# Projecting the second attention's values during the search for the peak of silu * up, and moving the large loads to another queue

**Trace summary.** One profiled execution on the slowest core, in us unless ns is written; L12 is line 12 of the kernel. 1 busy time (PEld: TensorE's weight loads), 2 busy tenths in 40 slices (PEclk: granted clock), 3 DMA queues, 4 the chain that ended last, 5 costly groups with the idle time before them and its releaser, 6 DMA issues. The chain is left out here.

```text
span 4117.9 us, 51878 instructions
## 1 busy us (share of the span) xinstructions
PE 3640.8 (88%) x18748; PEld 2543.4 (62%) x18748; DVE 2403.7 (58%) x4263; ACT 1570.6 (38%) x2591; POOL 1514.8 (37%) x1317
## 2 busy tenths in 40 slices
PE   6999999995699998069869999999977999999998
PEld 3444444442588877058745555555536899889997
DVE  4666666664555687866556677666636333333332
ACT  2444444442233675931123343334431233233331
POOL 2556565654211691000033344333314232333331
PEclk8999999996899999589979999999987999999999
DMA  3333333322355673565433333233344234433322
GB/s 121 86 109 96 90 94 102 110 82 82 113 176 175 208 243 138 189 227 164 146 101 81 111 98 105 80 104 103 90 162 148 54 87 95 95 80 89 90 54 26
DMA packets 226223, 474.43 MB, mean 115 GB/s; under 512 B 43184, under 2 KB 61488, under 8 KB 220720
## 3 DMA queue, kind: packets, MB, share of 16 engines
q1 hardware_dynamic: 194224, 378.83, 30.3%
q0 software_dynamic: 17920, 41.95, 5.7%
q10 hardware_dynamic: 13824, 50.34, 3.0%
HBM read 246.04 MB, written 132.12 MB: 92 GB/s over the span
## 5 line engine op out<-in xcount | busy, mean ns | idle before, releaser
L417 ACT ACTIVATE a_probs<-a_pst 128x512 f32<-128x512 f32 (+3 forms) x1024 | 462.6, 503 | 994.3 <-PE a_pst L936 523.4
L673 DVE TENSOR_REDUCE a_negmax<-a_pa 128x2 f32<-128x1024 f32 x256 | 313.8, 1226 | 257.9 <-PE a_pa L919 257.4
L936 PE MATMUL a_pst<-a_q_stack,a_k_stack 97*128 97x512 f32 (+3 forms) x1024 | 377.6, 431 | 34.5 <-issue 22.0
L670 DVE CUSTOM_DVE_ANT_0 a_pa<-a_pa,a_mask_row 128x384 f32<-128x384 f32 (+2 forms) x512 | 225.4, 482 | 266.9 <-PE a_pa L919 266.4
L548 POOL TENSOR_TENSOR a_acc<-a_acc,a_probs 128x512 f32<-128x512 f32 x256 | 321.4, 1288 | 147.4 <-ACT a_probs L417 147.4
L936 PEld LDWEIGHTS a_pst<-a_q_stack,a_k_stack 97*128 97x128 f32 x1024 | 184.7, 195 | 266.4 <-ACT a_probs L417 163.5
L2491 PE MATMUL e_ph<-e_xt_hi,e_w_hi 128*128 128x320 f32 x1024 | 317.6, 310 | 1.5 <-issue 1.5
L2491 PE MATMUL e_ph<-e_xt_lo,e_w_hi 128*128 128x320 f32 x1024 | 317.4, 310 | 0.0
L2491 PE MATMUL e_ph<-e_xt_hi,e_w_lo 128*128 128x320 f32 x1024 | 317.3, 310 | 0.0
L2144 POOL DMA_INDIRECT out<-e_out,e_target_i x80 | 127.1, 1588 | 480.1 <-DVE e_out L2389 315.7
L2410 DVE TENSOR_TENSOR e_g_lo<-e_g,e_g_hi 128x640 fp32r<-128x640 f32 x128 | 106.1, 829 | 332.4 <-ACT e_g_hi L2238 332.4
(11 more groups left out here) (276 smaller groups left out, 9024.0 us busy)
## 6 DMA issues: line engine op xcount, KB each, us to landing
b_raw<-up_raw SPq DMA_DIRECT2D x96, 512.0 KB, 4.4
a_q_stack<-a_qk_hi SPq DMA_DIRECT2D x512, 64.0 KB, 2.0
a_k_stack<-a_qk_hi SPq DMA_DIRECT2D x512, 64.0 KB, 2.0
e_raw<-in_w SPq DMA_DIRECT2D x16, 2048.0 KB, 9.4
gate_raw<-f_out ACTq DMA_DIRECT2D x48, 512.0 KB, 2.6
f_work<-gate_raw SPq DMA_DIRECT2D x96, 256.0 KB, 4.5
up_raw<-f_out ACTq DMA_DIRECT2D x48, 512.0 KB, 4.3
a_ctx_raw<-in_ctx_t SPq DMA_DIRECT2D x16, 1024.0 KB, 8.0
```

Source lines behind the costliest of these rows:

```text
L417: act.activation(probs[:, k % 2, j, 0:(q1 - q0) * P], pst[:, n % NS, q0 * P:q1 * P], ACT.Exp, scale=SCALE).then_inc(s_exp, 1)
L670: dve.tensor_tensor_reduce(tile, tile, mask_row[:, PW - (k1 - k0) * P:PW], 1.0, -3.0e38, ALU.add, ALU.max, negmax[:, j + u, q:q + 1]).then ...
L673: dve.tensor_reduce(negmax[:, j:j + 2, q:q + 1], pa[:], AX.X, ALU.max).then_inc(s_max, 1)
L936: mm = pe.matmul(out[:, q0 * P:q1 * P], k_stack[0:NR, y % 2, j, k * P:(k + 1) * P], q_stack[0:NR, y % 2, j, q0 * P:q1 * P], start=True, st ...
```

**Starting point.**

- median time of three runs: 4116.81 us
- time of the profiled execution, its span: 4119.7 us, 4117.9 us
- busy: TensorE, VectorE, ScalarE, GpSimd: 88%, 58%, 38%, 37%
- loop of the first attention: about 60 to 960 us
- search for the peak, first to last magnitude on ScalarE: 1647.4 to 1768.6 us
- last down projections: to about 2045 us
- second attention's first transposes: from 2071.6 us
- loop of the second attention: about 2150 to 3010 us
- L1771, ScalarE: magnitude of silu, x44: 1043 ns each
- L1764, ScalarE: sigmoid, x24: 1135 ns each
- L1834, VectorE: conversion of up, x48: 747 ns each
- L1097 and L1814, VectorE: sigmoid and silu to integers, x24 each: 690 and 1280 ns

**Reference program.**

```python
x = x + jnp.tanh(g_xattn[0]) * _L0_xattn_ref(_layernorm(x), ctx_1024, ctx_1024, ...)  # 16 heads of 32, no mask
x = x + jnp.tanh(g_ffn[0]) * _L0_ffn_ref(_layernorm(x), w_gate, w_up, w_down)          # 512 -> 1536 -> 512
x = x + jnp.tanh(g_xattn[1]) * _L1_xattn_ref(_layernorm(x), ctx_1024, ctx_1024, ...)  # rope, causal, window 256
x = x + jnp.tanh(g_ffn[1]) * _L1_ffn_ref(_layernorm(x), router_w, router_b, w1, b1, w2, b2)  # 8 experts, top 2

# in both attentions the keys and values come from the context, which no block changes:
q, k, v = proj(query, Wq, bq), proj(key, Wk, bk), proj(value, Wv, bv)
probs = softmax(q @ k.T * Dh ** -0.5)          # rope on q and k, and the mask, in the second only
out = (probs @ v) @ Wo.T + bo

# the first MLP rounds every tensor with ONE scale, taken from the peak over the whole tensor:
def act_qdq(x):
    qmax = 2.0 ** 15 - 1.0
    scale = jnp.maximum(jnp.max(jnp.abs(x)) / qmax, 1e-12)
    return jnp.clip(jnp.round(x / scale), -qmax - 1.0, qmax) * scale
up, gate = act_qdq(x @ w_up.T), act_qdq(x @ w_gate.T)
sig = fixed_qdq_u16(jax.nn.sigmoid(gate))
gate = act_qdq(gate * sig)                     # silu
o = act_qdq(gate * up)                         # its scale needs the peak of silu * up
return o @ lpbq_dequant(w_down).T
```

**Modification.** The second attention's values are no longer projected in its loop. The MLP's back projects them while it searches for the peak: 32 tiles of 4 plain fp32 matmuls, without halves, on the context's and the weight's fp32 values; ScalarE copies each out of PSUM (spread over pairs 5 to 47) and issues its store to a scratch tensor of 8 MB. The context is loaded there in 16 halves of 512 KB, the weight in one load of 1 MB ahead of the gate's. RARE goes from 12 to 5, so VectorE alone does 9 pairs of 48, where it did 4. The second attention loads a sequence's values (1 MB) instead, has two buffers for them, and neither loads nor splits their weight. In both attentions the loads of x and context for sequence b + 2 (1 MB each) go from SyncE's queue, where they stood between the stacks of queries and keys and the row of maxima, to ScalarE's.

```diff
+    loaded = v_in is not None
+    NV, NW = (2, 2) if loaded else (1, 3)
...
-            if g == 0 and k in (1, 2):
+            if not loaded and g == 0 and k in (1, 2):
                 tiles.append(("v", b * ST + 1 + k))
...
-            if g == 3 and k >= 2 and ahead:
+            if not loaded and g == 3 and k >= 2 and ahead:
...
+            def load_v(b):
+                if b == 1:
+                    sp.wait_ge(s_w_lo[K], 1)
+                sp.dma_start(v_sb[:, b % 2], v_in[b].rearrange("t p d -> p t d")).then_inc(s_v_in[b % 2], 16)
...
             to_stack(0)
+            if loaded:
+                load_v(0)
             load_ctx(1)
             load_x(1)
             maximum_rows(0)
+            if loaded:
+                load_v(1)
...
                         load_residual(o + 1)
-                    if g == 3 and b + 2 < B:
-                        load_x(b + 2)
-                        load_ctx(b + 2)
                     if y + 1 < NY:
                         maximum_rows(y + 1)
...
+            def load_values(b):
+                act.wait_ge(s_pv, (b - 1) * G * ST)
+                act.dma_start(v_sb[:, b % 2], v_in[b].rearrange("t p d -> p t d")).then_inc(s_v_in[b % 2], 16)
+
+            def load_ahead(b):
+
+                act.wait_ge(s_t, b * ST)
+                act.dma_start(x_tile[:], x_in[b].rearrange("(t p) d -> p t d", p=P)).then_inc(s_x_in, 16)
+                act.wait_ge(s_ctx_lo, b * DT)
+                act.dma_start(ctx_raw[:], ctx_t[b]).then_inc(s_ctx_in, 16)
...
+                        if loaded and (g, k) == (1, 0) and 1 <= b < B - 1:
+                            load_values(b + 1)
+                        if (g, k) == (3, 0) and b + 2 < B:
+                            load_ahead(b + 2)
...
+                    if loaded and g == 0 and k == 0:
+                        pe.wait_ge(s_v_in[b % 2], (b // 2 + 1) * 16)
+                    if not loaded and g == 0:
...
-        RARE = 12
+        RARE = 5
+        NVT = B * ST
...
+        OUT = [5 + m * 42 // (NVT - 1) for m in range(NVT)]
...
+            def load_context(h):
+
+                if h >= 4:
+                    sp.wait_ge(s_pv, 2 * h - 6)
+                sp.dma_start(c_half[h % 4], ctx_t[h // 2][:, :, h % 2 * 2 * P:(h % 2 + 1) * 2 * P]).then_inc(s_ctx[h % 4], 16)
...
             for n in range(NR):
                 load(n)
+            sp.dma_start(wv[:], wv_in).then_inc(s_wv, 16)
+            load_context(0)
             sp.dma_start(gate_col[:], gate).then_inc(s_gate, 16)
             for n in range(NR, NPAIR + NR):
                 load(n)
+                for h in range(1, NVT // 2):
+
+                    if n == (NR + h if h < 4 else OUT[2 * h - 7] + NR):
+                        load_context(h)
...
+            def values_out(m):
+                act.wait_ge(s_pv, m + 1)
+                if m >= 2:
+                    act.wait_ge(s_v_store[m % 2], m // 2 * 16)
+                act.activation(v_new[:, m % 2, :], pv[:, m % 4, :], ACT.Copy).then_inc(s_v_new, 1)
+
+            def store_values(m):
+                act.wait_ge(s_v_new, m + 1)
+                act.dma_start(v_out[m // ST, m % ST], v_new[:, m % 2, :]).then_inc(s_v_store[m % 2], 16)
...
+                for m in range(NVT):
+                    if OUT[m] == n:
+                        if m:
+                            store_values(m - 1)
+                        values_out(m)
+            store_values(NVT - 1)
...
+            for m in range(NVT):
+                if m == 0:
+                    pe.wait_ge(s_wv, 16)
+                pe.wait_ge(s_ctx[m // 2 % 4], (m // 8 + 1) * 16)
+                if m >= 4:
+                    pe.wait_ge(s_v_new, m - 3)
+                for d in range(DT):
+                    mm = pe.matmul(pv[:, m % 4, :], c_half[m // 2 % 4][:, d, m % 2 * P:(m % 2 + 1) * P], wv[:, d, :],
+                                   start=(d == 0), stop=(d == DT - 1))
+                mm.then_inc(s_pv, 1)
```

More of the change, by code:

```diff
@@ L53, in f32, with attention @@
     return ap.bitcast(F32)
-def attention(nc, layer, x_in, x_out, h_out, hmax_out, ctx_t, w_in, cols, bo_in, gate, consts):
+def attention(nc, layer, x_in, x_out, h_out, hmax_out, ctx_t, v_in, w_in, cols, bo_in, gate, consts):
     rope = masked = layer == 1
+    loaded = v_in is not None
+    NV, NW = (2, 2) if loaded else (1, 3)
     presum = not masked
@@ L87, in attention @@
         sem = stage_semaphores(nc, ctx, tag)
-        w_hi = sb("w_hi", [P, 3, DT, D], F32R)
-        w_lo = sb("w_lo", [P, 3, DT, D], F32R)
+        w_hi = sb("w_hi", [P, NW, DT, D], F32R)
+        w_lo = sb("w_lo", [P, NW, DT, D], F32R)
         wo = sb("wo", [P, DT, D])
@@ L103, in attention @@
         k_stack = sb("k_stack", [P, 2, HG, S], F32R)
-        v_sb = sb("v_sb", [P, ST, D])
+        v_sb = sb("v_sb", [P, NV, ST, D])
         probs = sb("probs", [P, 2, HG, PW])
@@ L187, in attention @@
         s_v_out = sem("s_v_out")
+        s_v_in = [sem("s_v_in0"), sem("s_v_in1")]
         s_stack = [sem("s_stack0"), sem("s_stack1")]
@@ L240, in attention @@
         SWAP = [(i + HD // 2) % HD for i in range(HD)]
-        raw_of = [att[:, 0:DT, :], v_sb[:],
+        raw_of = [att[:, 0:DT, :], v_sb[:, NV - 1],
                   probs[:].rearrange("p a j q -> p (a j q)")[:, 0:DT * D].rearrange("p (d q) -> p d q", d=DT)]
@@ L257, in fillers @@
                 tiles.append(("o", (b - 1) * ST + O_STEPS.index((g, k))))
-            if g == 3 and k >= 2 and ahead:
+            if not loaded and g == 3 and k >= 2 and ahead:
                 tiles.append(("v", (b + 1) * ST + k - 2))
             return tiles
-        order = [("t", t) for t in range(ST)] + [("qk", n) for n in range(4)] + [("v", t) for t in range(2)]
+        order = [("t", t) for t in range(ST)] + [("qk", n) for n in range(4)]
+        if not loaded:
+            order += [("v", t) for t in range(2)]
         for y in range(NY):
@@ L323, in _ @@
             load_x(0)
-            for m in range(3):
+            for m in range(NW):
                 sp.dma_start(raw_of[m], w_in[m]).then_inc(s_w[m], 16)
@@ L379, in context @@
                     act.wait_ge(s_qk, 2 * b * G)
-                    act.wait_ge(s_v, b * ST)
+                    if not loaded:
+                        act.wait_ge(s_v, b * ST)
                 act.activation(ctx_hi[:, d, :], ctx_raw[:, d, :], ACT.Copy).then_inc(s_ctx_hi, 1)
@@ L406, in values @@
                     act.wait_ge(s_pv, (n // ST * G - 1) * ST + n % ST + 1)
-                act.activation(v_sb[:, n % ST, :], bank("v", n), ACT.Copy).then_inc(s_v_out, 1)
+                act.activation(v_sb[:, 0, n % ST, :], bank("v", n), ACT.Copy).then_inc(s_v_out, 1)
+            def load_values(b):
[6 more added lines that the diff above has]
+                act.dma_start(ctx_raw[:], ctx_t[b]).then_inc(s_ctx_in, 16)
             def exponential(y, k, j):
@@ L453, in _ @@
                 transposed(t)
-            act.wait_ge(s_w[2], 16)
-            act.activation(w_hi[:, 2], raw_of[2], ACT.Copy).then_inc(s_w_hi, 1)
+            if not loaded:
+                act.wait_ge(s_w[2], 16)
+                act.activation(w_hi[:, 2], raw_of[2], ACT.Copy).then_inc(s_w_hi, 1)
             act.wait_ge(s_const, NCONST)
@@ L462, in _ @@
                     turned(n)
-            for t in range(2):
+            for t in range(0 if loaded else 2):
                 values(t)
@@ L472, in evacuate @@
                     sums_out(y - 1)
-                if g == 0 and k in (2, 3):
+                if not loaded and g == 0 and k in (2, 3):
                     values(b * ST + k)
@@ L477, in evacuate @@
                         transposed((b + 1) * ST + t)
-                if g == 3 and k == 3 and b + 1 < B:
+                if not loaded and g == 3 and k == 3 and b + 1 < B:
                     values((b + 1) * ST)
-                if g == 0 and k == 0 and b:
+                if not loaded and g == 0 and k == 0 and b:
                     values(b * ST + 1)
@@ L727, in _ @@
                 transposed_low(t)
-            dve.wait_ge(s_w_hi, 3)
-            dve.tensor_tensor(w_lo[:, 2], raw_of[2], f32(w_hi[:, 2]), ALU.subtract).then_inc(s_w_lo[2], 1)
+            if not loaded:
+                dve.wait_ge(s_w_hi, 3)
+                dve.tensor_tensor(w_lo[:, 2], raw_of[2], f32(w_hi[:, 2]), ALU.subtract).then_inc(s_w_lo[2], 1)
             dve.wait_ge(s_const, NCONST)
@@ L954, in value_products @@
                         pe.wait_ge(s_po_out, y)
-                    if g == 0:
+                    if loaded and g == 0 and k == 0:
+                        pe.wait_ge(s_v_in[b % 2], (b // 2 + 1) * 16)
+                    if not loaded and g == 0:
                         pe.wait_ge(s_v_out, b * ST + k + 1)
@@ L958, in value_products @@
                     h = g * HG + j
-                    lhs = ones[:] if with_ones else v_sb[:, k, h * HD:(h + 1) * HD]
+                    lhs = ones[:] if with_ones else v_sb[:, b % NV, k, h * HD:(h + 1) * HD]
```

(35 more changed lines are left out.)

**Forecast.** The prediction took TensorE, busy 804.87 of 860 us, to bound the second attention's loop. Its terms, -91 + 12 - 14 - 3 + 17 = -79 us, gave 4038 us, range 4003 to 4080.

**Effect.** The kernel now needs 1.2% less time.

The changed kernel takes 4066.43 us (median of four runs, 4056.31 to 4068.26), the kernel before on the same chip 4115.66 us (4108.75 to 4117.94): a ratio of 0.9876, 95% interval 0.9857 to 0.9895. The profiled execution took 4067.53 us, its span is 4065.7 us. The granted clock over the span is 0.946 where it was 0.937. The profiled execution of the kernel before took 4119.7 us, 4 us above the median of its runs here and 9 us above that of its runs beside the experiments, so differences between profiles are good to some microseconds only.

The account below looks back on a forecast made before the run.

Parts of the forecast that it names:

- its two largest terms: Second attention: removing value tiles saves 91 us, about 12 back; moving loads off SyncE's queue saves about 14.
- the step mis-sized as 14 us: Second attention: TensorE's 20.5 us of waits are for the row of maxima behind loads; moving them saves about 14.
- the step mis-sized as 82 us: Second attention: value tiles removed, 91 us saved, about 12 back, and 3 saved by loading 1 MB less in its prologue.
- the uncovered row: Second attention's loop: without the value tile, the next row's wait shows, seven times about 2 us; about 12 us back.
- the smaller load: Second attention's prologue: it loads 1 MB less, saving 3 us.
- The second attention's start: 13 us expected: Second attention's cold prologue: two value tiles removed at clock 0.50 save 10 us, loading 1 MB less saves 3.
- The search for the peak: 17 us expected: Search stage grows by 17 us: VectorE 10, ScalarE 9 net, DMA perhaps 3, gate's load 4; projections free on TensorE.
- 4 as said: Search for the peak: the gate's load waits behind 1.5 MB, costing 4 us.
- 3 us were put for DMA: Search for the peak: DMA share rises from 0.60 with 17 MB more on top of 25, costing perhaps 3 us.
- TensorE at half clock through the search: Search: clock stays 0.50, 32 tiles take 220 us, stage grows 100, not 17; about 4121 us; chance of slower 0.05.
- the first attention gains nothing: First attention: it shows no such wait ahead of its scores, so moving its loads gains nothing.

**Why the total stayed inside the range although its two largest terms did not hold.**

**Main cause.** The gain of about 49 us has two sources, and the larger is the move of the loads, which now land before the row of maxima is issued, not that of the value projections. With the loads moved alone the kernel took 4079.31 us, 31.8 less than the kernel before on the same chip (4111.12 us); with the values moved alone 4103.5 us, 7.6 less; with both, in its own comparison, 49.2 less. Either way round the loads are worth more: once the values are moved, moving the loads too takes the median from 4103.5 to 4066.43 us. In the second attention the two nearly add up in the profiles: 35.2 us from the loads, 30.9 from the values, 64.6 from both. But the values pay for their 31 us with 16 to 19 us in the search for the peak.

**Where the loads' gain came from: the step mis-sized as 14 us.** The prediction read 20.5 us of waits ahead of the first scores as the row of maxima behind 2 MB of loads, and took 14 us of them as the saving. That the wait was for this row was right: with the loads moved alone one wait of 1.7 us was left. SyncE's instructions of the kernel before, at the start of a sequence:

```profile
2336.59 0.43 SPq L302 DMA_DIRECT2D a_x_tile<-x  x1
2337.07 0.57 SPq L307 DMA_DIRECT2D a_ctx_raw<-in_ctx_t  x1
2338.76 0.53 SPq L297 DMA_DIRECT2D a_q_stack<-a_negmax_t  x1
```

and TensorE's first scores behind them:

```profile
2348.94 0.66 PE L936 MATMUL a_pst<-a_q_stack,a_k_stack 97*128 97x384 f32 x1 [5.91 <-issue]
```

The row is issued 1.7 us behind the loads and the scores start 10.2 us after its issue. Over the loop the row took 1.8 us to land in the median and 10.1 at most; in the changed kernel the most is 2.2 us. These are the landing times of the rows of maxima in the loop, from issue, before and then changed:

```profile
DMA to landing us min/median/max: 1.8/1.8/10.1
```

```profile
DMA to landing us min/median/max: 1.8/1.8/2.2
```

The size was wrong because the waits are not all that the late row costs. Busy time of the kernel before in the ten microseconds after that gap:

```profile
2349.00:2359.00 10.00, 10.00 (x50) 6.24 (x50) 3.02 (x17) 3.54 (x7) 0.00 (x0) 0.62 0.44 113
```

TensorE is fully busy there, but at a granted clock of 0.62, with 50 matmuls where a full-clock stretch of the same loop has about 61. With the loads moved alone one sequence took 109.0 us instead of 115.6 (means of five), four of the five at a clock of 1.00, and the loop 855.9 instead of 890.8, 34.9 us less, of which the waits named are 19. What half clock costs in this loop can be read from two sequences with the loads moved alone that have the same matmuls and the same waits; the second has one stretch of 3.4 us at half clock and took 1.4 us more, 0.4 us for each microsecond:

```profile
2495.23:2603.97 108.74, 104.71 (x676) 60.71 (x676) 76.79 (x221) 45.33 (x104) 45.25 (x49) 1.00 0.39 108
2603.97:2714.16 110.19, 106.19 (x676) 61.60 (x677) 76.83 (x221) 45.23 (x104) 45.29 (x49) 0.98 0.39 106
```

Over the loop the trace has 37 us less at half clock with the loads moved, about 16 us by this price (an estimate); with the 19 us of waits that is the gain.

**Queue or moment.** The move did not only change the queue, it also issued the loads earlier. In the changed kernel, at the same change of sequence:

```profile
2322.13 0.39 ACTq L429 DMA_DIRECT2D a_x_tile<-x  x1
2322.56 0.73 ACTq L431 DMA_DIRECT2D a_ctx_raw<-in_ctx_t  x1
```

```profile
2339.46 0.53 SPq L303 DMA_DIRECT2D a_q_stack<-a_negmax_t  x1
```

The loads land within 10.5 us, at 2333.0 us; the row is issued 16.9 us behind them, when they are done. What was in SyncE's queue beside them was not spared. These are the landing times of its small transfers of queries and keys (L297 of the changed kernel), first those issued from 2322 to 2333 us, beside the loads in ScalarE's queue, then those from 2294 to 2307 us, without them:

```profile
DMA to landing us min/median/max: 2.0/6.0/7.8
```

```profile
DMA to landing us min/median/max: 2.0/2.0/2.4
```

One that was issued 0.4 us behind the load of x took 6.4 us. And in the first attention of the kernel before, where loads and row share SyncE's queue but the row is issued 6 to 8 us behind the context's load, the rows of the changes of sequence landed after 1.8 us. So what these traces show is that the row must not be in flight together with the loads; that a queue of its own would have been enough they speak against, and no run tried the earlier moment in SyncE's queue. The Trainium skill, page "DMA: Bandwidth & Descriptors", section "Queues, rings and completion order", says that SyncE and ScalarE each own a queue with a ring on every one of the same 16 DMA engines, and that an engine alternates between the queues that have work. The trace agrees with the shared engines; that a small transfer gets past bulk in the other queue by that alternation it does not show (6.0 us in the median against 2.0).

**Where the values' gain went: the step mis-sized as 82 us.** The prediction took 81 us for 30 tiles in the loop and 10 for two in the cold start, gave 12 back for the uncovered row and 3 more for the smaller load. What came was 31 us with the loads where they were, and 29.4 on top of the moved loads (966.0 to 936.6 us). The price of a tile was right: four tiles per sequence are 48 matmuls of 0.225 us, 10.8 us. But a sequence shortened by 3.2 us only (109.0 to 105.8). The changed kernel's TensorE at a change of sequence shows what takes the place of the tiles:

```profile
2337.74 0.28 PE L955 MATMUL a_pa<-a_ident,a_negmax 128*16 128x128 f32 x1
...
2339.03 0.64 PE L992 MATMUL a_psm<-a_probs,a_ones 128*32 128x256 f32 x8
2341.33 0.41 PE L966 MATMUL a_pst<-a_q_stack,a_k_stack 97*128 97x384 f32 x1 [1.66 <-issue]
...
2343.60 0.47 PE L949 MATMUL a_pa<-a_qk_hi 32*128 32x128 f32 x2 [1.15 <-ACT a_qk_hi L414]
```

The row needs 3.6 us from the transposed maxima to the scores; 1.66 of it is now idle, as the prediction said ("about 2 us"). It named only that. There are two more: 0.6 to 1.3 us for ScalarE's keys 2 us later, and 1.75 us for VectorE's row maxima 30 us later, where the kernel with the loads alone waits 0.8 us; the steps with value tiles had also given the other engines time. In all TensorE's idle time per sequence rose by 3.7 us, from 4.0 (104.70 of 108.74 us busy, loads alone) to 7.7 (98.06 of 105.76). The rest goes with the clock: behind these gaps 10.2 us of every sequence run at the half-clock level (0.95 over the sequence, against 1.00 with the tiles). Busy time of the changed kernel there:

```profile
2332.00:2342.00 10.00, 8.34 (x65) 4.56 (x65) 8.37 (x21) 2.80 (x9) 3.43 (x4) 0.99 0.61 159
2342.00:2352.00 10.00, 8.85 (x41) 5.43 (x41) 5.14 (x18) 4.09 (x8) 3.01 (x4) 0.50 0.35 91
2352.00:2362.00 10.00, 10.00 (x67) 5.56 (x65) 6.18 (x23) 4.25 (x9) 3.61 (x4) 1.00 0.46 125
```

10.8 less 3.7 is 7.1 us, and 3.2 came, so the clock's share is about 4 us by subtraction, the same 0.4 us for each microsecond at half clock as above. A run that filled the first gap with useless matmuls bears out part of it: the stretches at half clock shrank from 10.2 to about 5.5 us per sequence and the sequence by 1.4 us, to 104.4, that is 0.3 us for each microsecond less at half clock, or 3 us for 10.2. So the clock's share is 3 to 4 us per sequence, an estimate; that run's median, 4064.52 us beside 4066.43, does not resolve the gain. The Trainium skill, page "TensorE: Matmul & The Clock Gate", section "Terms", puts the penalty at the throttled time times the missing share of the clock, here half, which would be 5.1 us per sequence; this loop paid less, 0.3 to 0.4 us for each microsecond. TensorE also waits in those stretches. What no run settled is how much would come back if all three gaps were filled.

**The second attention's start: 13 us expected, nothing came that is clear of the spread.** From the last down projection to the first scores it took 78.0 us before and 77.8 with the loads alone; the three kernels without the value tiles, whose code is the same here, took 75.6, 78.5 and 80.3. The two cold value tiles were not the end of that path: without them TensorE waits 5.03 us for VectorE's maxima in the changed kernel, and 12.76 us instead of 9.50 for the row, which now stands behind 3 MB in SyncE's queue (values, context and x) instead of 2.

**The search for the peak: 17 us expected, 16.2 came.** The terms were of the right kind. The wait for the gate ahead of the first magnitude went from 13.4 to 17.6 us, 4 as said. The rest is ScalarE with its copies, and where 3 us were put for DMA, ScalarE waited 10.2 us for its stores (read from its waits; no run isolated it); in turn the last pair is no longer VectorE's alone, and the time from ScalarE's last magnitude to VectorE's final reduction went from 7.9 to 3.5 us. ScalarE's waits of the changed kernel in the search:

```profile
ACT b_tanh_g L1854 <- DMA b_gate_col<-in_g_ffn: 17.6, 1, 17.6
ACT b_v_new L1847 <- DMA v<-b_v_new: 10.2, 8, 3.2
ACT b_prod_q L1837 <- DVE b_pair_peak L1911: 7.8, 7, 1.9
```

**TensorE at half clock through the search: did not happen.** The way to the slower side was that 32 tiles would take 220 us at 0.50. From 1660 to 1780 us TensorE was granted 0.96 in the mean, 1.00 in the piece from 1680 to 1700 us (48 records in 20 us), and it was not what ended the stage.

**The sum.** Predicted: -82 for the values in the second attention (tiles, uncovered row, smaller load), -14 for the loads there, +17 for the search, -79 us in all. Measured in the profiles: -29.4 for the values on top of the loads, -35.2 for the loads, +16.2 for the search, -4.4 in the first two stages, about -52 us. The loads' term was too small by 21 us, the values' too large by 53. The total stayed inside the range of 4003 to 4080 us because the errors have opposite signs, and that is luck: with the loads worth 14 us in the second attention the time would have been about 4088 us (an estimate, 4066.43 plus 21), outside it. That the first attention gains nothing held in its loop: a sequence took 116.1 us in the kernel before and in the changed one. The 4.4 us of the first two stages lie within what profiles differ by: 7.7 and 2.1 us shorter in the two others with moved loads, and 1.6 without the move.

**What to carry to other kernels.**

A small transfer that the next matmul waits for should not be in flight together with megabytes that are needed much later: issue the bulk early enough to have landed, and do not count on a second queue to let the small one pass (here 6.0 us beside the bulk in the other queue, 2.0 without). The move of the bulk had no cost that the runs show, and was worth more here than 384 projection matmuls taken off the bottleneck engine. Work removed from the busiest engine is worth its time only as long as it was not also the cover for someone else's latency: before counting it, ask for each removed tile which wait ended behind it. And where a gap opens in TensorE's stream, price the stretch behind it at the clock that the profile grants there, not the gap alone.

**What the runs showed that was not expected.**

- A gap of the same length did and did not lower the clock: 1.70 us ahead of one sequence of the kernel before was followed by a whole sequence at 1.00, while 1.66 to 2.08 us in the changed kernel, with a second gap of 0.6 to 1.3 us 2 us later, was followed by 10.2 us at the half level in each of the seven changes of sequence. With the first gap filled and the second left, the fall there was 3.4 us in five of seven, 6.8 in one and none in one. What decides, the second gap or the missing value tiles behind it, no run separates.
- A wait for a transfer can stand in the profile as "issue": the 20.5 us ahead of the second attention's first scores in the kernel before were for the row of maxima, which the run with the loads moved alone proved (1.7 us left).
- The first attention has the same order in SyncE's queue and no late row: its row is issued 6 to 8 us behind the context's load, not 1.7, and lands 2.1 us ahead of the scores. In 900 us its waits ahead of the scores put down to "issue" are 1.4 us.
